# Graph attention on one core: a new order of the parts on TensorE and VectorE, eight slots for the matching matrices, two operands of VectorE in PSUM

## What was changed

On TensorE the order of parts goes from turn_alpha, turn_top, spread_top, fill, add_up (lag 3) to turn_alpha, add_up (lag 4), turn_top, fill, spread_top. On VectorE it goes from maxima, compare, at_ends, score, relate, multiply to maxima, multiply, compare, score, at_ends, relate. The matrices `same` get eight slots for four. The target columns are copied to PSUM, and the comparison reads them there and is one tensor_tensor. The exponentials go to PSUM, and the multiply is one tensor_tensor for both heads. The turned scores and maxima share one PSUM bank, and the spread maxima, exponentials and columns another; the semaphore waits follow the new buffers.

```diff
--- before.py
+++ after.py
@@ -1788,22 +1788,23 @@
                 dst_row = sb("e2_dst", [P, four, PER, P], F16, ctx)
                 keep2 = sb("e2_keep", [2 * PER, four, P], BF16, ctx)
                 fresh = sb("e2_fresh", [2 * PER, four, P], F32, ctx)
-                same = sb("e2_same", [P, four, PER, P], F32, ctx)
+                same = sb("e2_same", [P, DEEP, PER, P], F32, ctx)
                 prod = sb("e2_prod", [P, 2 * PER, GW], F32, ctx)
                 alpha = sb("e2_alpha", [P, four, 2 * PER], F32, ctx)
                 top_ = sb("e2_top", [2 * PER, 2, P], F32, ctx)
                 top_end = sb("e2_topend", [P, 2, PER, 2], F32, ctx)
-                rel, pr = (sb("e2_" + n, [P, 2, 2 * PER], F32, ctx) for n in ("rel", "pr"))
+                rel = sb("e2_rel", [P, 2, 2 * PER], F32, ctx)
                 tops = sb("e2_tops", [P, four, PER, 2], F32, ctx)
                 weighted = sb("e2_weighted", [P, 2, PER, QW], F32, ctx)
                 rows = sb("e2_rows", [P, 2, PER, RW], F32, ctx)
                 zero = sb("e2_zero", [P, EP // UNITS], F32, ctx)
                 q_p = [bank(f"e2_qp{j}", ctx, P, 2, QW) for j in range(4)]
                 sum_p = [bank(f"e2_sump{j}", ctx, P, 2, QW) for j in range(2)]
+                turns = bank("e2_turns", ctx, P, 512)
+                alpha_t, top_p = turns[0:2 * PER, 0:P], turns[:, P:P + 2 * PER]
                 mid = bank("e2_mid", ctx, P, 512)
-                alpha_t, spread_p = mid[0:2 * PER, 0:P], mid[:, P:P + 2 * PER]
-                top_p = bank("e2_topp", ctx, P, 2 * PER)
-                ready = sem("e2_ready")
+                spread_p, pr, col = mid[:, 0:2 * PER], mid[:, 2 * PER:4 * PER], mid[:, 4 * PER:5 * PER]
+                ready, col_made = sem("e2_ready"), sem("e2_cols")
                 (idx_made, attr_moved, fresh_made, same_made, filled, multiplied, alpha_made, alpha_turned, top_made, top_turned,
                  ends_made, spread, rel_made, tops_kept, pr_made, weighed, summed, taken, tops_taken, cleared) = (
                      sem("e2_" + n) for n in ("idxs", "attrs", "freshs", "sames", "filled", "multiplied", "alphas", "alphat", "topm",
@@ -1874,22 +1875,21 @@
                     def _(pe):
                         def turn_alpha(un):
                             wait(pe, alpha_made, un.n + 1)
-                            wait(pe, rel_made, un.n)
+                            wait(pe, ends_made, un.n)
+                            hold(pe)
+                            pe.transpose(alpha_t, alpha[:, un.at(four), :], eye).then_inc(alpha_turned, 1)
+
+                        def turn_top(un):
+                            wait(pe, top_made, un.n + 1)
+                            hold(pe)
+                            pe.transpose(top_p, top_[:, un.p, :], eye[0:2 * PER, 0:2 * PER]).then_inc(top_turned, 1)
+
+                        def spread_top(un):
+                            wait(pe, ends_made, un.n + 1)
                             wait(pe, tops_kept, un.n)
                             hold(pe)
-                            pe.transpose(alpha_t, alpha[:, un.at(four), :], eye).then_inc(alpha_turned, 1)
-
-                        def turn_top(un):
-                            wait(pe, top_made, un.n + 1)
-                            wait(pe, ends_made, un.n)
-                            hold(pe)
-                            pe.transpose(top_p, top_[:, un.p, :], eye[0:2 * PER, 0:2 * PER]).then_inc(top_turned, 1)
-
-                        def spread_top(un):
-                            wait(pe, ends_made, un.n + 1)
-                            hold(pe)
                             for t in range(PER):
-                                mm = pe.matmul(spread_p[:, 2 * t:2 * t + 2], same[:, un.at(four), t, :], top_end[:, un.p, t, :],
+                                mm = pe.matmul(spread_p[:, 2 * t:2 * t + 2], same[:, un.s, t, :], top_end[:, un.p, t, :],
                                                start=True, stop=True)
                             mm.then_inc(spread, 1)
 
@@ -1900,7 +1900,7 @@
                                 wait(pe, multiplied, un.n * 4 + (j - 3))
                                 hold(pe)
                                 for t in range(2):
-                                    mm = pe.matmul(q_p[j][:, t, :], same[:, un.at(four), 2 * j + t, :], q_g[:, un.at(four), 2 * j + t, :],
+                                    mm = pe.matmul(q_p[j][:, t, :], same[:, un.s, 2 * j + t, :], q_g[:, un.at(four), 2 * j + t, :],
                                                    start=True, stop=True)
                                 mm.then_inc(filled, 1)
 
@@ -1910,10 +1910,10 @@
                                 wait(pe, taken, un.n * 4 + (j - 1))
                                 hold(pe)
                                 for t in range(2):
-                                    mm = pe.matmul(sum_p[j % 2][:, t, :], same[:, un.at(four), 2 * j + t, :], weighted[:, un.p, 2 * j + t, :],
+                                    mm = pe.matmul(sum_p[j % 2][:, t, :], same[:, un.s, 2 * j + t, :], weighted[:, un.p, 2 * j + t, :],
                                                    start=True, stop=True)
                                 mm.then_inc(summed, 1)
-                        pipeline(pe, [(turn_alpha, 2), (turn_top, 2), (spread_top, 2), (fill, 0), (add_up, 3)], UNITS, DEEP)
+                        pipeline(pe, [(turn_alpha, 2), (add_up, 4), (turn_top, 2), (fill, 0), (spread_top, 2)], UNITS, DEEP)
 
                     @block.scalar
                     def _(act):
@@ -1937,8 +1937,7 @@
 
                         def weigh(un):
                             wait(act, rel_made, un.n + 1)
-                            wait(act, weighed, un.n - 1)
-                            act.activation(pr[:, un.p], rel[:, un.p], ACT.Exp, scale=D ** -0.5).then_inc(pr_made, 1)
+                            act.activation(pr, rel[:, un.p], ACT.Exp, scale=D ** -0.5).then_inc(pr_made, 1)
 
                         def keep_top(un):
                             wait(act, rel_made, un.n + 1)
@@ -1965,10 +1964,12 @@
                     def _(dve):
                         def compare(un):
                             s = un.at(four)
+                            wait(dve, same_made, un.n)
+                            dve.tensor_copy(col, dst_col[:, bass.ds(un.n * PER, PER)]).then_inc(col_made, 1)
                             wait(dve, dst_in[s], un.landed_of(four, 1))
-                            wait(dve, summed, (un.n + 1 - four) * 4)
-                            dve.scalar_tensor_tensor(same[:, s], dst_row[:, s], 0.0, bcast_last(dst_col[:, bass.ds(un.n * PER, PER)], P),
-                                                     ALU.add, ALU.is_equal).then_inc(same_made, 1)
+                            wait(dve, summed, (un.n + 1 - DEEP) * 4)
+                            wait(dve, col_made, un.n + 1)
+                            dve.tensor_tensor(same[:, un.s], dst_row[:, s], bcast_last(col, P), ALU.is_equal).then_inc(same_made, 1)
 
                         def score(un):
                             wait(dve, got[un.s], un.landed(PER))
@@ -2005,14 +2006,13 @@
 
                         def multiply(un):
                             wait(dve, pr_made, un.n + 1)
+                            wait(dve, tops_kept, un.n + 1)
                             wait(dve, summed, (un.n - 1) * 4)
-                            wait(dve, attr_moved, un.n + 1)
-                            for h in range(2):
-                                mm = dve.scalar_tensor_tensor(weighted[:, un.p, :, h * GW:(h + 1) * GW],
-                                                              bcast_last(pr[:, un.p].rearrange("p (t h) -> p h t", h=2)[:, h], GW),
-                                                              1.0, feats[:, un.s], ALU.mult, ALU.mult)
-                            mm.then_inc(weighed, 1)
-                        pipeline(dve, [(maxima, 2), (compare, 0), (at_ends, 2), (score, 1), (relate, 2), (multiply, 3)], UNITS, DEEP)
+                            dve.tensor_tensor(weighted[:, un.p].rearrange("p t (h f) -> p t h f", h=2),
+                                              pr.rearrange("p (t h) -> p t h", h=2).unsqueeze(3).to_broadcast([P, PER, 2, GW]),
+                                              feats[:, un.s].unsqueeze(2).to_broadcast([P, PER, 2, GW]),
+                                              ALU.mult).then_inc(weighed, 1)
+                        pipeline(dve, [(maxima, 2), (multiply, 3), (compare, 0), (score, 1), (at_ends, 2), (relate, 2)], UNITS, DEEP)
 
 
         def edges3():
```

More of the change, by code:

```diff
@@ L1876, in turn_alpha @@
                             wait(pe, alpha_made, un.n + 1)
-                            wait(pe, rel_made, un.n)
-                            wait(pe, tops_kept, un.n)
+                            wait(pe, ends_made, un.n)
                             hold(pe)
@@ L1889, in spread_top @@
                             wait(pe, ends_made, un.n + 1)
```

(3 more changed lines are left out.)

## The computation

```python
h = _layernorm(x, ln1_g, ln1_b)
q, k, v = ((h @ W + b).reshape(n, HEADS, C) for W, b in ...)
e = (edge_attr @ We).reshape(-1, HEADS, C)
alpha = jnp.sum(q[tgt] * (k[src] + e), axis=-1) / math.sqrt(C)
amax = jax.ops.segment_max(alpha, tgt, num_segments=n)
ex = jnp.exp(alpha - amax[tgt])
den = jax.ops.segment_sum(ex, tgt, num_segments=n)
a = ex / (den[tgt] + 1e-08)
agg = jax.ops.segment_sum(a[:, :, None] * (v[src] + e), tgt, num_segments=n)
```

## Baseline

| what | value |
|---|---|
| time, median of 3 | 5006.02 us (5005.99 to 5009.96) |
| profiled execution | 5016.45 us, span 5014.7 us |
| mean granted TensorE clock | 0.80 |
| TensorE matmul busy, whole span | 3148.3 us (63%) |
| VectorE busy | 3218.2 us (64%) |
| ScalarE busy | 1620.8 us (32%) |
| GpSimd busy | 3468.1 us (69%) |
| edge pass of the attention stage | first comparison at 2476.6 us, last matmul of the row sums at 3702.1 us |

### Profiler output for the unedited kernel

The page is one execution under the profiler, slowest core; times in us unless marked ns, Lnnn a source line. Parts: engine busy times, 40 slices in busy tenths (PEclk is TensorE's granted clock), DMA queues, the critical chain, the costliest instruction groups (busy, mean ns, idle before and its releaser), DMA issues. The chain is left out here.

```text
span 5014.7 us, 79536 instructions
## 1 busy us (share of the span) xinstructions
PE 3148.3 (63%) x16421; PEld 2450.8 (49%) x16421; DVE 3218.2 (64%) x8135; ACT 1620.8 (32%) x4109; POOL 3468.1 (69%) x3443
## 2 busy tenths in 40 slices
PE   3355555555355555556588888888857565666666
PEld 2255454555233333334478788788845233343333
DVE  8666666666355555557555565555647688888885
ACT  7311111111244444444222222222213344444442
POOL 6677777777677777774477666666623677777773
PEclk9999999999955555555577777777765889988986
DMA  2133333333466676671466666666621566666662
GB/s 55 45 76 75 74 75 75 76 74 76 115 205 209 207 211 206 206 209 49 153 239 232 230 235 224 235 229 229 237 82 41 155 183 183 183 183 180 184 181 74
DMA packets 666451, 775.94 MB, mean 155 GB/s; under 512 B 259392, under 2 KB 529587, under 8 KB 666388
## 3 DMA queue, kind: packets, MB, share of 16 engines
q1 hardware_dynamic: 404340, 454.83, 29.6%
q0 software_dynamic: 111360, 133.32, 11.6%
q10 hardware_dynamic: 150688, 187.09, 10.3%
HBM read 428.34 MB, written 346.54 MB: 155 GB/s over the span
## 5 line engine op out<-in xcount | busy, mean ns | idle before, releaser
L1839 POOL DMA_INDIRECT e_feats<-n_tab,e_idx x808 | 815.9, 1010 | 377.7 <-issue 230.3
L652 POOL DMA_INDIRECT rec_s<-r_rec,r_place_i x808 | 827.4, 1024 | 246.9 <-issue 224.3
L2052 POOL DMA_INDIRECT e_bg<-b_tab,e_idx x808 | 770.2, 953 | 257.9 <-issue 218.5
L1583 POOL DMA_INDIRECT e_x<-in_x,e_idx x707 | 731.9, 1035 | 237.5 <-issue 212.7
L614 PE MATMUL r_got<-r_seen,r_hot_t 128*128 128x25 f32 x1616 | 379.7, 388 | 452.4 <-issue 316.8
L614 PEld LDWEIGHTS r_got<-r_seen,r_hot_t 128*128 128x128 f32 x1616 | 359.9, 328 | 468.5 <-issue 324.6
L1903 PE MATMUL e_qp<-e_qg,e_same 128*128 128x194 f32 x1616 | 499.6, 495 | 41.6 <-DVE e_same L1970 41.1
L1903 PEld LDWEIGHTS e_qp<-e_qg,e_same 128*128 128x128 f32 x1616 | 468.8, 311 | 42.3 <-issue 42.3
L556 DVE SCALAR_TENSOR_TENSOR r_junk<-r_row,key,consts 128x128 bf16<-128x128 int32 x808 | 237.7, 349 | 345.3 <-DMA r_row<-in_src_flat 345.3
L1637 PE MATMUL e_z<-e_attr,e_we 32*128 32x512 f32 x202 | 205.3, 1117 | 278.0 <-DMA e_x<-in_x,e_idx 159.7
L2092 PE MATMUL e_z<-e_h,e_w 128*128 128x512 f32 x404 | 259.2, 727 | 187.8 <-ACT e_h L2112 187.8
(11 more groups left out here) (370 smaller groups left out, 7031.2 us busy)
## 6 DMA issues: line engine op xcount, KB each, us to landing
run<-e_rows ACTq DMA_DIRECT2D x404, 256.0 KB
run<-e_rows ACTq DMA_DIRECT2D x101, 784.0 KB, 5.8
q_rows<-e_zero SPq DMA_DIRECT2D x101, 776.0 KB
e_qg<-q_rows SPq DMA_DIRECT2D x101, 776.0 KB, 4.3
r_row<-in_src_flat SPq DMA_DIRECT2D x202, 256.0 KB
a_rows<-e_zero SPq DMA_DIRECT2D x101, 512.0 KB
e_ag<-a_rows SPq DMA_DIRECT2D x202, 256.0 KB, 3.8
e_dst<-dst_keys SPq DMA_DIRECT2D x101, 256.0 KB
```

The source lines that it names most:

```text
L652: pool.indirect_dma_start(rec_s, bass.IndirectOffsetOnAxis(place_i[:, ch.s, t:t + 1], 0), rec[:, ch.s, t, :], None).then_inc(sent[ch.s], 16)
L1583: pool.indirect_dma_start(sent_x[:, un.s, q, h, :], None, a["x"], bass.IndirectOffsetOnAxis(idx[:, un.s, h, q:q + 1], 0)).then_inc(got[un. ...
L1839: pool.indirect_dma_start(feats[:, un.s, t, 0:D], None, n_tab, bass.IndirectOffsetOnAxis(idx[:, un.at(four), t:t + 1], 0)).then_inc(got[un ...
L2052: pool.indirect_dma_start(b_g[:, ch.s, t, :], None, b_tab, bass.IndirectOffsetOnAxis(idx[:, ch.s, t:t + 1], 0)).then_inc(got[ch.s], 16)
```

## On the chip

The edit saved 4.1% of the run time.

The changed kernel takes 4803.26 us (4794.16 to 4806.16, 4 runs) against 5007.41 us (4 runs): a ratio of 0.9589, 95% interval 0.9572 to 0.9605. It is faster by 204 us, 7 us more than the lower end of the predicted range allowed. In the profiled execution (4794.16 us, span 4792.4 us) the edge pass runs from the first comparison at 2465.1 us to the last row sum at 3482.5 us: 1017.4 us, against 3702.1 - 2476.6 = 1225.5 us before. In this pair of executions (spans of 5014.7 and 4792.4 us) the pass accounts for 208 of 222 us; it also began 11.5 us earlier, though the change touches nothing ahead of it.

The account below looks back on a forecast made before the run. The prediction took TensorE to bound the attention stage at about 12.0 us a step. A gain of 1.4 us x 100 steps, less about 5 us for depth, made 135 us, so 4870 us, range 4810 to 4955.

Parts of the forecast that it names:

- TensorE bounds the old order: Attention stage, 101 steps of about 12.0 us: TensorE sets the time, busy 86.65 us in 100 at mean clock 0.79.
- Two waits of TensorE, 1.6 us a step, are filled with ready work: TensorE's waits before spreading (1.0 us) and turn of maxima (0.6 us) take in sums and fill: up to 1.6 us off.
- The clock stays high through most of the fill, up to 1.8 us: TensorE's fill: cutting the sparse stretch in two keeps the clock high, up to 1.8 us more off a step.
- the rival, a fill at low clock and steps of 12.3 us: TensorE's clock stays low through the fill, which waits for compare and scores: 5035 us; chance of slower 0.09.
- VectorE and TensorE make a loop of about 10 us: VectorE's 6.8 us a step, 2.3 us of spreading, a transpose and handovers make a loop of about 10 us.
- GpSimd needs 11.1 us if held, 10.0 if not, and the operands in PSUM may bring the second: GpSimd's gathers: 11.1 us a step, or 10.0 if no longer held during multiply and compare, which PSUM operands may bring.
- Between these, 10.6 us a step is likeliest: Attention stage: the new step likeliest at 10.6 us, between the loop and GpSimd figures.
- The term of 1.4 us a step: Attention stage: gain of 1.4 us a step over 100 steps.
- One more step of depth costs about 5 us: Attention stage pipeline: one more step of depth takes about 5 us off the gain.

## Looking back

### Why the kernel gained more than was predicted

The main cause of the gain is the pair of new orders, on TensorE and VectorE together. They shortened the loop of the two engines from 12.0 to 9.4 us a step, a step being one unit of 1,024 edges: with both orders, the multiply's and the comparison's operands still in SBUF, and a quarter of the gathers left out, the kernel took 4761.8 us. With all the gathers in, the orders alone took 4895.4 us, since GpSimd, whose gathers were held up behind VectorE's multiply and comparison, then needed 11.05 us a step. Reading one operand of each from PSUM ended that: a gather fell from 1.079 to 0.943 us, the step to 10.0 us and the time to 4803.3 us. So the orders alone brought about 115 us and the operands on top of them about 92. In the old order a faster GpSimd would have won nothing: with a quarter of its gathers left out, the old kernel stayed at 5018.2 us against 5014.0. The eight slots came with the orders in every run, and VectorE's new order was not run without TensorE's.

- **TensorE bounds the old order.** Right as far as the runs go: GpSimd did not, by the last two figures, and VectorE stood still for 4.9 us a step ahead of its scan, TensorE for 1.6 in all.
- **Two waits of TensorE, 1.6 us a step, are filled with ready work.** Only in small part. TensorE was busy 86.65 us in 100 of a 12.0 us step and is busy about 87 in 100 of a 10.0 us one, so its idle time went from 1.6 to 1.3 us. The wait of 0.6 us ahead of the turned maxima is gone and that ahead of the spreading fell from 1.0 to 0.4 us, but the fill now waits 0.9 us for the scores that empty its PSUM.
- **The clock stays high through most of the fill, up to 1.8 us.** Right, and in TensorE's account this is the bulk; the rival, a fill at low clock and steps of 12.3 us, did not come. The fill went from a mean of 497 to 343 ns a record, 1.9 us a step, and the spreading gained 0.4 us; the sums lost 0.6 us, as the low clock now falls on them more often (337 to 386 ns). Net 1.7 us, with the mean granted clock at 0.88 to 0.93 in place of 0.79. No run changes the clock alone. That it rose because the sparse stretch of transposes, waits and two-column matmuls was cut in two is argued, not shown.
- **VectorE and TensorE make a loop of about 10 us.** Right in kind, 0.4 to 0.6 us too long: 9.6 us in the changed kernel once a quarter of the gathers is left out, 9.4 with the old operands in SBUF.
- **GpSimd needs 11.1 us if held, 10.0 if not, and the operands in PSUM may bring the second.** Both figures were right: 11.05 us with the operands in SBUF, 10.0 with them in PSUM.
- **Between these, 10.6 us a step is likeliest.** This is the step that failed. It split the difference between a held and an unheld GpSimd, where the change decides for one of them. Both instructions that held gathers get an operand in PSUM, while the scores, which have always read one from PSUM, never held one: all gathers that began beside them took 0.94 to 0.95 us. So the hold had to go wholly, and the step was the longer of 10.0 and the loop: 10.0 us. The term of 1.4 us a step measured 2.0: the 100 steps from the first comparison to the last took 1189.8 us before and 985.8 after.
- **One more step of depth costs about 5 us.** It did not show. From the last comparison to the last row sum it was 35.7 us before and 31.6 after. With 204 us from the steps this makes the 208 us by which the edge pass fell.

The prediction credited the filled waits to TensorE's list. That list alone brings nothing: TensorE's new order with VectorE's old one took 5129.9 us, slower than before, as the row sums then stood 2.0 us a step waiting for a multiply that VectorE did last.

That the place of the operand does it, and not the instruction, is shown for the multiply: beside one tensor_tensor with both inputs in SBUF a gather took 2.15 us, and beside the same one with an input in PSUM 0.94 us. The kernel with both inputs of multiply and comparison in SBUF took 4901.5 us, at a mean of 1.065 us a gather. For the comparison no run sets its form apart from its operand: as a scalar_tensor_tensor with both inputs in SBUF it held gathers, as a tensor_tensor with one in PSUM it did not. The Trainium skill, SBUF — State Buffer, "Who interferes with whom", says that a VectorE instruction with two SBUF inputs contends with a GpSimd instruction that reads SBUF, and that one with at most one SBUF input, outside the two-port modes, does not. The traces agree on both: 0.94 us for gathers beside the scores or beside the new multiply, 1.63 us beside the old one.

### What to carry to other kernels

When an engine off the critical path is slowed by another's instructions, work out its step with and without the slowing, and ask of each slowing instruction whether the change removes the cause; the new step is the longest of the loops, not a mean of the cases. Reordering a software pipeline on one engine can cost time without the matching order on its partner (119 us here): look for what the moved part waits on, and where in the partner's list that is made. And where GpSimd's indirect gathers set the step, put one of the two tensor inputs of a VectorE instruction beside them into PSUM, if one is small. Where they do not, it isn't worth it: with a quarter of the gathers left out, the kernel with the operands in PSUM was 19 us slower than the one with them in SBUF, 14 of them in the edge pass.

### What the runs showed of the hardware

- A gather that GpSimd begins while VectorE runs a multiply or comparison with two inputs in SBUF ends about 0.82 us after that instruction: 1.71 us beside a comparison of 1.22 us, 1.63 us beside a multiply, against 0.94 us. One that began before the multiply, at 3296.90 against 3297.12 us, took 0.94 us.
- It is held only by the instruction in which it begins. With the multiply as two instructions (3001.59 to 3003.44 us), a gather that began in the first took 1.18 us and ended at 3003.38 us, before the second had ended. With the multiply as one instruction of 1.77 us, the gather took 2.15 us.
- VectorE paid next to nothing for the operand in PSUM: 1.769 us for the multiply of 1552 elements against 1.775 us from SBUF, and 1.220 against 1.216 us for the comparison (1.189 us at best from SBUF).
- TensorE's granted clock moves within a step. In the old order it fell during the spreading (0.82 from 3294 to 3295 us) and stood at 0.50 (the 1.2 GHz level) for most of the fill, after the stretch of transposes, waits and two-column matmuls. In the new order it mostly stays at 1.00 (2.4 GHz), with means of 0.88 to 0.93 over 100 us. With the waits put ahead of the sums, it was the sums that ran slow (518 ns a record) and the fill that ran fast (332 ns).
